# Second attention of a macaron network: five reorderings in the instruction lists of TensorE, ScalarE and VectorE

### What is the reference?

```python
x = L0_attn_hidden_states                               # (2, 1024, 256)
x = x + 0.5 * _L0_ffn_ref(_layernorm(x), ...)
x = x + _L0_attn_ref(_layernorm(x), ...)                # first attention, rope, 16 heads of 16
x = x + 0.5 * _L0_ffn_ref(_layernorm(x), ...)
x = x + 0.5 * _L1_ffn_ref(_layernorm(x), ...)           # 6 blocks
x = x + _L1_attn_ref(_layernorm(x), ...)                # second attention: the change acts here
x = x + 0.5 * _L1_ffn_ref(_layernorm(x), ...)           # 6 blocks
return x

def _L1_attn_ref(hidden_states, Wq, Wk, Wv, Wo, bo):
    NH, NKV, HD = (16, 4, 128)
    b, s, _ = hidden_states.shape
    q = (hidden_states @ Wq.T).reshape(b, s, NH, HD).transpose(0, 2, 1, 3)
    k = (hidden_states @ Wk.T).reshape(b, s, NKV, HD).transpose(0, 2, 1, 3)
    v = (hidden_states @ Wv.T).reshape(b, s, NKV, HD).transpose(0, 2, 1, 3)
    k_rep, v_rep = jnp.repeat(k, NH // NKV, axis=1), jnp.repeat(v, NH // NKV, axis=1)
    scores = jnp.einsum('bhqd,bhkd->bhqk', q, k_rep)
    scores = jnp.where(jnp.tril(jnp.ones((s, s), dtype=bool)), scores, jnp.finfo(scores.dtype).min)
    out = jnp.einsum('bhqk,bhkd->bhqd', jax.nn.softmax(scores, axis=-1), v_rep)
    return out.transpose(0, 2, 1, 3).reshape(b, s, NH * HD) @ Wo.T + bo
```

### What does the change do?

Only the lists in ORDER change. On TensorE the product m0 of the head before goes ahead of the key projection k0, and score tile s0 of the next head goes ahead of product m4. On ScalarE exponential 6 of the head before goes ahead of the high part of k0. On VectorE maximum 7 of the head before goes ahead of the low parts of k0 and k1, and the low part of the second half of the context (c1) of the head before goes ahead of maximum 4. The swaps with k0 and k1 take effect only where a group begins; those of s0 and m4 and of c1 and maximum 4 in every head.

```diff
         ORDER = dict(
-            pe=("s6 wo3- s7 k0' m0 t2 t3 k1' v0' v1' q0' m1 m2 m3 t4 t5 q1' m4 t6 t7 m5 "
-               "s0' s1' wo0 t8 m6 t9 wo1 t10 m7 s2' t11 w0' s3' m8 m9 m10 m11 s4' w1' "
+            pe=("s6 wo3- s7 m0 k0' t2 t3 k1' v0' v1' q0' m1 m2 m3 t4 t5 q1' s0' m4 t6 t7 m5 "
+               "s1' wo0 t8 m6 t9 wo1 t10 m7 s2' t11 w0' s3' m8 m9 m10 m11 s4' w1' "
                "s5' t0' t1' wo2"),
-            act=("k0 exp6- high2- k1 high3- exp7- q0 c0- high4- high5- q1 high6- high7- exp0 high8- high9- "
+            act=("exp6- k0 high2- k1 high3- exp7- q0 c0- high4- high5- q1 high6- high7- exp0 high8- high9- "
                "exp1 high10- w0 high11- exp2 exp3 c1- w1 exp4 high0 exp5 high1"),
-            dve=("k0 k1 max7- v0 low2- low3- inv0- v1 inv1- inv2- q0 inv3- c0- low4- low5- "
+            dve=("max7- k0 k1 v0 low2- low3- inv0- v1 inv1- inv2- q0 inv3- c0- low4- low5- "
                "q1 low6- inv4- inv5- max0 low7- wo0- low8- max1 low9- wo1- low10- inv6- "
-               "max2 max3 low11- w0 max4 c1- inv7- w1 max5 wo2- low0 max6 wo3- low1"),
+               "max2 max3 low11- w0 c1- max4 inv7- w1 max5 wo2- low0 max6 wo3- low1"),
         )
```

### What does the profiler show before the change?

How to read it: one execution, slowest core, us unless ns; L and a number is a source line. 1 busy time by engine, 2 the same in 40 slices (tenths; PEclk the granted TensorE clock), 3 DMA queues, 4 the chain that set the end, 5 groups by cost and what they waited for, 6 DMA issues and landing times. The chain is left out here.

```text
span 2481.5 us, 47479 instructions
## 1 busy us (share of the span) xinstructions
PE 2422.9 (98%) x15676; PEld 2047.7 (83%) x15676; DVE 1751.8 (71%) x4498; ACT 1545.8 (62%) x2531; POOL 465.4 (19%) x330
## 2 busy tenths in 40 slices
PE   7999999999999999999999999999999999999999
PEld 6865454789999899988888888888878899989998
DVE  6688987676656656777777777777777666666663
ACT  5525656656777777646555565565556677777773
POOL 1042000012233223410101011010100322332230
PEclk9998999999999999999999999999999999999999
DMA  4064340000121221100000000000000121220210
GB/s 171 1 165 75 53 62 28 35 35 18 52 60 27 53 60 27 39 22 1 22 1 22 1 21 22 1 21 22 0 34 1 44 54 25 60 61 19 60 35 26
DMA packets 102883, 95.22 MB, mean 38 GB/s; under 512 B 87056, under 2 KB 92048, under 8 KB 99344
## 3 DMA queue, kind: packets, MB, share of 16 engines
q1 hardware_dynamic: 101648, 92.49, 15.1%
q0 software_dynamic: 1024, 0.13, 0.0%
HBM read 60.89 MB, written 10.49 MB: 29 GB/s over the span
## 5 line engine op out<-in xcount | busy, mean ns | idle before, releaser
L462 PEld LDWEIGHTS ps<-w,hid 128*128 128x128 f32 x5376 | 702.6, 191 | 47.6 <-issue 5.4
L462 PE MATMUL ps<-w,hid 128*128 128x256 f32 x5376 | 715.5, 283 | 2.1 <-issue 1.7
L393 PE MATMUL ps<-xT,w 128*128 128x512 f32 x2688 | 700.5, 396 | 5.1 <-ACT xT L488 2.8
L675 DVE TENSOR_TENSOR hid<-gel,hid 128x512 fp32r<-128x512 f32 x448 | 369.3, 828 | 406.6 <-ACT hid L538 398.0
L393 PEld LDWEIGHTS ps<-xT,w 128*128 128x128 f32 x2688 | 477.0, 189 | 83.8 <-issue 6.7
L532 ACT ACTIVATE gel<-ps,b 128x512 f32<-128x512 f32 x448 | 304.0, 681 | 313.9 <-issue 303.7
L774 POOL TENSOR_TENSOR xb<-xn,rows 128x1024 f32 (+1 forms) x40 | 166.6, 4164 | 627.9 <-DVE xn L647 627.9
L538 ACT ACTIVATE hid<-gel 128x512 fp32r<-128x512 f32 x448 | 273.5, 623 | 0.0
L1069 PE MATMUL ps<-pT,v_sb 128*128 128x512 f32 (+3 forms) x1152 | 257.3, 354 | 2.1 <-DVE pT L1195 2.1
L1046 PE MATMUL ps<-k_sb,q_sb 128*128 128x512 f32 (+3 forms) x1152 | 245.6, 350 | 0.8 <-DVE q_sb L1213 0.7
L1183 DVE CUSTOM_DVE_ANT_0 ps<-ps,mask_row 128x128 f32<-128x128 f32 (+7 forms) x256 | 194.6, 760 | 71.2 <-PE ps L1046 68.7
(11 more groups left out here) (156 smaller groups left out, 2980.3 us busy)
## 6 DMA issues: line engine op xcount, KB each, us to landing
wraw<-in_wffn SPq DMA_DIRECT2D x12, 2048.0 KB, 8.1
wraw<-in_w_a SPq DMA_DIRECT2D x8, 1280.0 KB, 5.4
qk_dram<-rope_hl SPq DMA_DIRECT2D x16, 512.0 KB, 3.6
xT<-qk_dram SPq DMA_DIRECT2D x48, 128.0 KB, 5.4
x<-in_x SPq DMA_DIRECT2D x4, 512.0 KB, 8.1
xb<-in_wffn SPq DMA_DIRECT2D x2, 1024.0 KB, 7.1
rot<-in_rot SPq DMA_DIRECT2D x1, 2048.0 KB, 15.3
xb<-in_wffn SPq DMA_DIRECT2D x1, 2048.0 KB, 14.8
```

Of the source, the lines that this page charges most:

```text
L393: last = nc.tensor.matmul(ps[:, HPS + j % 4, :], w[par][:, wp, 0, k * HIDDEN + j * PART:k * HIDDEN + (j + 1) * PART], xT[:, xp, k, bass.ds ...
L462: last = nc.tensor.matmul(y_ps[:, t, :], hid[:, hp, j % 4, t * PART:(t + 1) * PART], w[par][:, wp, 1, j * DIM:(j + 1) * DIM], start=j == 0 ...
L675: nc.vector.tensor_tensor(hid[:, 1, j % 4, :], gel[:, j % 4, :], hid[:, 0, j % 4, :].bitcast(f32), ALU.subtract).then_inc(low_done, 1)
```

### How fast was the old version?

| | |
|---|---|
| time, median of 3 runs | 2477.14 us (2477.06 to 2483.34) |
| profiled execution, own time | 2483.37 us |
| its span | 2481.5 us |
| mean granted TensorE clock | 0.994 |
| TensorE matmul busy | 2422.9 us (98%) |
| TensorE weight load busy | 2047.7 us (83%) |
| VectorE busy | 1751.8 us (71%) |
| ScalarE busy | 1545.8 us (62%) |
| GpSimd busy | 465.4 us (19%) |

### What did the forecast say?

TensorE was taken to bound the second attention; four waits, 5.7 + 2.5 + 1.0 + 1.9 = 11.1 us, were cut to 9.6 us for waits just behind, giving 2467.5 us, range 2462 to 2474.5 us.

### Did it help?

The kernel now needs 0.96% less time.

| | before | after |
|---|---|---|
| median of 16 runs | 2482.02 us | 2458.86 us |
| range | 2477.06 to 2492.84 us | 2451.62 to 2476.25 us |
| profiled execution, own time | 2483.37 us | 2456.14 us |
| its span, granted clock | 2481.5 us, 0.994 | 2454.3 us, 0.996 |

The ratio is 0.9904, with a 95% interval of 0.9889 to 0.992: faster by 1.0%, 20 to 28 us. That is more than twice the gain that was predicted.

What follows compares the result with a forecast made beforehand.

Steps and rivals of the forecast that it cites:

- that only the waits in the matmuls' list can be won: Second attention: TensorE's matmuls run back to back except where a group begins, so only its waits there, 11.1 us, are winnable.
- Exponential 6, priced at 5.7 us: Seven group beginnings: key half k1 waits for exponential 6, behind the key copy; putting it first wins 5.7 us.
- The waits for the value copy and ahead of the key half k0: Group beginnings: maximum 7 moved ahead wins q0's 2.5 us value-copy wait; m0 covers 1.0 us before k0.
- The low part of c1: Ahead of maximum 4 it mostly fits VectorE's gap; turned values come about 0.35 us earlier, winning most of 1.9 us.
- Score tile 0 (s0) ahead of the product m4: On TensorE, in the second attention: the move only swaps work on a busy engine, worth nothing.
- The rival, that a late maximum 4 eats the gain: All 32 heads: maximum 4 delayed 0.3 to 0.4 us; exponential 4 holding up score tile 6 costs up to 12.8 us, about 2480.

### Why the kernel gained more than twice what was predicted

The prediction was right in the direction and in how exponential 6 holds up the key projection, and wrong in the size: 9.6 us forecast, 2462 to 2474.5 us, and 2458.86 us measured, 23.2 us below the 2482.02 us of before. The main cause of the measured outcome is that TensorE, which bounds the second attention, lost time at three kinds of places and the change removed all three: the beginnings of the groups (of four heads that share a key and value projection), worth 13.1 us when the three moves there were made alone; the output pieces that waited for the low part of the context in every head, 8.7 us with that low part alone moved ahead of maximum 4; and the product m4 that waited in every head of the loop, 3.2 us with score tile 0 alone moved ahead of it. They add to 25.0 us, and the whole change took 24.6 us from the second attention, as far as ends read to 0.1 us tell them apart.

**The step that failed: that only the waits in the matmuls' list can be won.** The prediction took TensorE's matmuls to be back to back except at group beginnings, and summed their listed waits to 11.1 us. These waits did go, but more than as much again was lost in time that the matmul rows call busy: from end to end of the second attention, with as many matmuls, their idle time fell by 11.4 us and their busy time by 13.1 us. A short wait does not show in the matmul rows: the weights of m4 had idled 0.30 us, and its matmul starts at 1432.24 us, while the matmuls ahead of it are drawn to 1432.38 us. A longer one shows too small: ahead of the key half k1 the matmuls' row has 0.82 us of waiting, the weight loads' row 1.05 us, and with exponential 6 alone moved ahead the step over a group's beginning (from one copy of a context half to the next) shrank by 1.07 us. The Trainium skill says in "Perfetto Trace Analysis", section "Tensor Engine Instruction (MATMUL, LD_WEIGHTS)", that the profiler estimates a TensorE instruction's end from its size and a delay of SBUF instead of observing it. Both rows fit that.

**Exponential 6, priced at 5.7 us: right in mechanism, too small.** Moved alone ahead of the key copy it took 7.8 us from the second attention, about 1.07 us at each of seven beginnings. It had stood behind the key copy for 3 us with its maximum long done, and the second key half (k1) had waited for the bank that it reads.

**The waits for the value copy and ahead of the key half k0, priced at 3.5 us together: right in mechanism, too small.** The first query half had waited for the copy of the first value half out of the bank that they share, k0 for the last output addition. All three moves at the beginnings took 13.1 us, so product m0 ahead of k0 and maximum 7 ahead of the low key parts added 5.3 us to exponential 6; how these divide between the two was not measured. The weight loads had idled 4.7 us ahead of that query half alone, where the matmuls' list had 2.5 us. A part may be left behind: VectorE now idles some 1.5 us before maximum 7, the low part of k0 comes behind it, and the weights of the first value half wait about 0.5 us for that in five groups.

**The low part of c1 (the second half of the context) ahead of maximum 4, priced at 1.9 us: the largest miss.** The prediction saw that what follows both would come earlier, by 0.35 us, and priced only the head with the turned values (the transposed values, made once a group), because only that wait was listed for the matmuls. The output piece behind c1 needs its low part in every head; before, its weights idled 0.17 us in a plain head (one without them and away from a group's beginning), put down to "issue". With this move alone the weights of that piece started 0.20 us earlier in plain heads and 0.65 us earlier in the head with the turned values, counted from the high part of c1; the step from c1 to the next head's first context half fell by 0.19 and 0.66 us, 8.7 us in all.

**Score tile 0 (s0) ahead of the product m4, priced at nothing: wrong.** TensorE was not busy all of that time: m4 needs the low part of its key tile, and its weights idled 0.30 us for it in 24 heads, all inside the loop. Score tile 0 of the next head, which does not need that part, fills the time: with that move alone the step from the first to the second half of the context went from 12.39 to 12.26 us, and the second attention took 3.2 us less. Of the 0.30 us only 0.13 came back. The Trainium skill, in "TensorE: Matmul & The Clock Gate", section "Step-by-step: what each phase is for", says that weight loads can be pulled ahead of the matmuls in flight. The row fits that: m4's weights start at 1432.23 us with 0.30 us idle before them, while the projection's matmuls ahead of them run to about 1432.38 us by the profile. That this overlap is what kept the other 0.17 us was not tested by a run.

So neither list is the price. The matmuls' waits were too small everywhere, 11.1 us against 24.6 us measured. Of the weight loads' idle time 29.0 us went: 14.0 us at the projections, where 13.1 us were won, 7.8 us at the outputs, where 8.7 us were won, and 7.2 us at the products, where 3.2 us were won. It told the place each time, came near the gain at two of the three, and was no bound on it.

**The rival, that a late maximum 4 eats the gain: did not happen.** With the low part of c1 moved ahead alone, no step got longer by more than 0.03 us. In plain heads maximum 4 did come later, by 0.19 us instead of the 0.3 to 0.4 us feared, and after the whole change exponential 4 ends 0.26 us before the weights of score tile 6 start, where it was 0.63 us: the delay was real and found room.

### What carries over to other kernels?

On an engine whose matmul ends are modelled, read the waits of the weight loads beside those of the matmuls, and look above all for a small wait that recurs: 0.13 us won in each of 24 heads is 3.1 us, more than a listed wait of 0.4 us in seven groups. Where the bounding engine waits for one short link of another engine's list, put that link ahead of longer work that is not yet due, or put independent work of its own ahead of the wait. To measure such moves, time a repeated step in the trace: most plain steps here repeated to a few hundredths of a microsecond and the step with a group's beginning to about 0.2, where whole runs of one kernel spread by ten and more.

### What did the runs show of the hardware that was not expected?

The same head runs slower inside the loop than in the first group, which is written out: before the change 23.12 us in a plain head of the loop and 22.82 us in the first group. From the start of the last two matmuls of the product m3 to the copy of the first context half (c0) it is 0.43 us there and 0.51 us in the loop, and from the start of the low part of c0 to that of the weights of the next product, m4, 1.34 and 1.41 us, together about the 0.13 us by which a step from c0 to the second half's copy c1 is longer in the loop (12.26 and 12.39 us). With the whole change a plain head of the loop takes 22.81 us, as little as one written out: here, where TensorE no longer waits for them, the slower links cost nothing. Waits in the loop compare with values worked out in registers; that this is what slows them was not tried.

VectorE idles some 1.5 us, put down to "issue", before maximum 7 where that is the first work of a pass:

```profile
DVE ps L1183 <- issue: 7.7, 5, 1.7
```

That is VectorE's wait after the change, five times, as often as the loop turns back. Before, the wait for the key copy covered that place. Whether the turn of the loop is its cause was not tried either.
